# A Mamba and expert block on one core: the last backward pass taken one sequence at a time, and the side work placed anew

## The chip, the cores and the metric

The kernel runs on one core of a Trainium2 chip. The time is that of one execution on the device, in microseconds (us). The engines are named as in the profile: PE is TensorE, DVE is VectorE, ACT is ScalarE, POOL is GpSimd, and SP is the queue that issues the DMAs.

## What is computed

Sixteen sequences of 256 tokens with 128 features go through one block. The core of the reference, cut to what matters here:

```python
h = _layernorm(x) * (1 + ca) + sa
# one direction; d_inner 256, d_state 16
u = silu(conv(xi) + convB);  dt, Bm, Cm = split(u @ xpW.T)
delta = softplus(dt @ dtW.T + dtB);  A = -exp(Alog)
def step(h, ins):                       # over the 256 tokens
    dA = exp(d_t[:, :, None] * A)
    h = h * dA + (d_t * u_t)[:, :, None] * B_t[:, None, :]
    y_t = einsum('bdn,bn->bd', h, C_t)
y = (y + u * Dp) * silu(z);  return y @ outW.T
# both directions, then the experts
x = x + ga * 0.5 * (y_fwd + flip(mamba_b(flip(h))))
h = _layernorm(x) * (1 + cb) + sb
x = x + gb * top2_of_8_experts(h)       # 128 -> 256 -> gelu -> 128, softmax over the two
```

## The kernel before

The sixteen sequences go through in eight chunks (NCH) of two sequences (CB), so a chunk is 512 tokens wide (CT). A chunk has 32 steps (NSTEP). Steps 0 to 15 are the forward direction, one step for each of the 16 states (NS). Steps 16 to 31 are the backward direction. A step works on 128 partitions of channels by 1024 elements: 2 halves of the channels (ND), 2 sequences, 256 tokens. It has five parts:

- SP loads one row of B and one of C, spread over all partitions (`load_b`, `load_c`), into rings of four.
- ACT makes `decay` = exp(delta times A) in PSUM, two activations of 510 elements, into a ring of two (`step`). It waits for the scan two steps before.
- POOL makes `drive` = du times B (`drive_step`), into a ring of four. The table `BESIDE` says how early: with the number b, drive t waits for hc t-b-2, so it starts together with scan t-b.
- DVE runs the scan over the tokens (`scan`, L893) and then, one step late, multiplies by C (`times_c`, L901), which gives `hc` in a ring of four.
- PE adds `hc` up in PSUM by eight transposes (`nsum`, L399). hc t waits for nsum t-4.

Everything else is side work: norms, projections, convolution, softplus, output projection, router and the eight experts. Beside the backward and forward steps of one chunk run the last stages of the chunk before and the first stages of the next one. Each engine runs one queue in order. The tables `PE_SIDE`, `ACT_SIDE`, `DVE_PRE`, `DVE_SIDE`, `POOL_SIDE` and `SP_SIDE` say behind which step each piece stands. In `PE_SIDE`, "convF0/1" means the piece convF0 in PSUM bank 1. A piece waits until the piece before it in its bank has been read (`wait_bank`, `emptied`). Names used below: ybF is the transposed output of the forward direction (`y_back`), convF and zF are the next chunk's convolution and gate branch, xdF its projection (L363), uF their silu on ACT, deB the delta of the backward direction, gapexp the exponential for the routing weights, routeB the DVE piece that waits for it, hid and eo the two layers of an expert (L433, L442), comb the weighted sum of them on DVE (L964, L966), attT and res the end of the attention part (L915), du the product of delta and u on POOL.

Chunk 0 has no side work of a chunk before it, chunks 2 to 6 are one rolled loop, and chunk 7 has none of a next chunk. After step 31 of chunk 7 comes an ending with nothing beside it: gate, `y_back`, output projection, attention scaling, residual, norm, router, and eight experts for 512 tokens, one after the other.

Of the kernel before, what the change touches and what calls it, by code (L numbers as in the profile page):

```python
# [69 lines left out]
EVERY = [use for use, _ in PE_ORDER]  # L70


def emptied(use, i):

    c = i - 1
    if use.startswith("gr"):
        return "gb_s", int(use[2:]) + 1
# [40 lines left out]
def build(nc, x_l, modpack, wpack, bc_rows, out_l):  # L118
    ctx = ExitStack()
    with ctx:  # L120
# [85 lines left out]
        acc = sb("acc", [P, TT, DM])  # L206

# [980 lines left out]
```

## Time and profile before

| | us |
|---|---|
| median of three runs | 1286.88 (1285.58 to 1291.25) |
| the profiled execution | 1287.36 |
| its span, first to last instruction | 1285.5 |
| scan 0 of chunk 7 to the end of the last hc | 1087.1 to 1230.4 |
| ending, from the last hc to the end of the span | 55.1 |

The time of an execution is 1.9 us above its span. In the timeline a row that carries "[5.04 <-PE yT L399]" says that the engine sat idle 5.04 us before it, and what ended the idle time. The chain of waits lists what the end of the kernel hung on, piece by piece; "issue" in it is time in which the engine waited for nothing that the profile shows.

### The profile page before, as it was taken

Reading aid. Unit: us, or ns where it says so; the run is one execution under the profiler, and the core shown is the slowest. Engines: PE = TensorE matmul, PEld = TensorE weight load, DVE = VectorE, ACT = ScalarE, POOL = GpSimd, SP = SyncE. Lnnn points to the kernel's source line nnn. Section 1 sums busy time; section 2 is a strip of 40 time slices with the busy share of each in tenths; the row PEclk is TensorE's granted clock in tenths of the full one; section 3 lists DMA queues with packets and bytes.
Section 4 is the critical chain, followed back from the end, with each engine's and each line's share of the span. In section 5 each row is a group of like instructions: output and inputs, shape, how many; then the busy total and the mean of one; then the engine's idle time right before and its main releaser. Section 6 shows DMA issues by size and latency. Waiting matters only on the chain.

```text
span 1285.5 us, 16751 instructions
## 1 busy us (share of the span) xinstructions
PE 962.1 (75%) x5088; PEld 692.6 (54%) x5088; DVE 1100.9 (86%) x1166; ACT 877.5 (68%) x1284; POOL 776.0 (60%) x354
## 2 busy tenths in 40 slices
PE   6676657778776987778786786778877797766768
PEld 4365444646555564646545464565645566454546
DVE  1779799879989798898898798897998979999933
ACT  5574647868676884968668685877848687685523
POOL 0585685656775575756765658665768558567510
PEclk9777769989889998889998898898987899998889
DMA  4254343334244342533333332443325334344300
GB/s 176 69 159 117 112 146 109 105 127 125 89 154 117 102 130 79 168 96 121 114 108 122 123 116 93 123 130 116 122 76 176 96 101 141 111 123 134 87 17 9
DMA packets 78444, 146.01 MB, mean 114 GB/s; under 512 B 8880, under 2 KB 8880, under 8 KB 78256
## 3 DMA queue, kind: packets, MB, share of 16 engines
q1 hardware_dynamic: 78384, 145.34, 36.8%
q8 instruction: 21, 0.34, 0.1%
q14 instruction: 39, 0.32, 0.1%
HBM read 142.16 MB, written 3.15 MB: 113 GB/s over the span
## 4 chain that ended last, share of the span: by engine, by line
DVE 27%; issue 27%; PE 22%; ACT 20%; DVEq 1%; DMA 1%; POOL 1%; ACTq 0%; SPq 0%; POOLq 0%
DVE hc L901 14%; PE bank L348 7%; ACT decay L673 6%; DVE state L893 6%; ACT L673 4%; PE bank L442 4%; PE yT L399 3%; DVE acc L966 3%; PE bank L433 2%; PE decay L433 1%; PE bank L407 1%; ACT szT L616 1%; ACT g L728 1%; ACT xn L698 1%; PE bank L381 1%
## 5 line engine op out<-in xcount | busy, mean ns | idle before, releaser
L1089 POOL TENSOR_TENSOR drive<-du,b_sb 128x1024 f32<-128x1024 f32 x256 | 682.0, 2686 | 357.6 <-DVE hc L901 303.6
L893 DVE TENSOR_TENSOR_SCAN state<-decay,drive 128x1024 f32<-128x1024 f32 x256 | 585.4, 2287 | 70.0 <-ACT decay L673 33.7
L901 DVE TENSOR_TENSOR hc<-state,c_sb 128x1024 f32<-128x1024 f32 x256 | 401.0, 1567 | 38.6 <-PE yT L399 37.8
L673 ACT ACTIVATE decay<-delta,amat 128x510 f32<-128x510 f32 x512 | 330.5, 681 | 138.0 <-DVE state L893 137.0
L399 PE MATMUL yT<-wt,hc 128*128 128x128 f32 x2048 | 294.6, 303 | 98.7 <-DVE hc L901 98.5
L399 PEld LDWEIGHTS yT<-wt,hc 128*128 128x128 f32 x2048 | 268.7, 159 | 133.2 <-DVE hc L901 106.6
L348 PE MATMUL bank<-hT,wconv 128*128 128x512 f32 x256 | 141.6, 715 | 4.7 <-ACT y L681 4.7
L433 PE MATMUL bank<-h2T,wt 128*128 128x512 f32 x224 | 117.2, 635 | 37.1 <-DVE acc L964 21.7
L442 PE MATMUL bank<-wt,g 128*128 128x128 f32 x960 | 122.4, 285 | 25.7 <-ACT g L728 23.0
L442 PEld LDWEIGHTS bank<-wt,g 128*128 128x128 f32 x960 | 115.9, 199 | 42.0 <-ACT g L728 34.8
L348 PEld LDWEIGHTS bank<-hT,wconv 128*128 128x128 f32 x256 | 58.8, 237 | 78.8 <-issue 71.3
L673 ACT ACT_TABLE_LOAD x72 | 92.4, 1283 | 1.3
L1077 POOL TENSOR_TENSOR du<-delta,u 128x1024 f32<-128x1024 f32 x15 | 38.6, 2571 | 79.5 <-DVE wexp L950 74.5
L433 PEld LDWEIGHTS bank<-h2T,wt 128*128 128x128 f32 x224 | 36.3, 193 | 75.1 <-ACT g L718 28.9
L966 DVE SCALAR_TENSOR_TENSOR acc<-bank,wexp,acc 128x128 f32<-128x128 f32 x212 | 59.3, 340 | 8.8 <-PE bank L442 8.3
L718 ACT COPY g<-bank 128x512 f32<-128x512 f32 x56 | 32.7, 585 | 41.6 <-PE bank L433 41.6
L610 ACT ACTIVATE u<-bank,wt 128x512 f32<-128x512 f32 x32 | 21.9, 687 | 52.3 <-PE bank L348 52.2
L356 PE MATMUL bank<-wt,hT 128*128 128x256 f32 x128 | 38.5, 427 | 23.7 <-ACT sp_r L641 11.4
L681 ACT COPY y<-bank 128x512 f32<-128x512 f32 x32 | 17.8, 582 | 49.1 <-PE bank L407 49.1
L407 PE MATMUL bank<-wt,gT 128*128 128x128 f32 x128 | 24.6, 337 | 33.3 <-DVE gT L910 22.4
L337 PE MATMUL bank<-wt,xn 128*128 128x128 f32 x60 | 16.2, 422 | 40.4 <-ACT szT L616 32.2
L356 PEld LDWEIGHTS bank<-wt,hT 128*128 128x128 f32 x128 | 23.9, 202 | 38.4 <-ACT szT L616 13.8
(138 smaller groups left out, 1029.7 us busy)
## 6 DMA issues: line engine op xcount, KB each, us to landing
b_sb<-bc_rows SPq DMA_DIRECT2D x256, 256.0 KB, 3.4
c_sb<-bc_rows SPq DMA_DIRECT2D x256, 256.0 KB, 3.6
wt<-wpack SPq DMA_DIRECT2D x1, 2304.0 KB, 12.2
x_in<-x_l SPq DMA_DIRECT2D x8, 256.0 KB, 4.2
x<-x_l SPq DMA_DIRECT2D x8, 256.0 KB, 2.7
out_l<-acc SPq DMA_DIRECT2D x8, 256.0 KB, 5.2
bc_rows<-xdbl SPq DMA_DIRECT2D x16, 64.0 KB, 1.9
wt<-wpack SPq DMA_DIRECT2D x1, 966.0 KB, 6.8
```

What stands on the lines that cost most here:

```text
L348: last = nc.tensor.matmul(dst, wconv[:, d, j, k * P:(k + 1) * P], hT[:, :, at:at + SEQ], start=(j == 0), stop=(j == TAPS - 1))
L356: last = nc.tensor.matmul(dst[:, h * DI:(h + 1) * DI], hT[:, b, at:at + P], inw[:, d, DI:2 * DI], start=True, stop=True)
L399: last = nc.tensor.matmul(yT[:, s, k * P:(k + 1) * P], hc[:, n % HB, k, s * P:(s + 1) * P], ident, start=False, stop=(n == NS - 1 and k == ...
L407: last = nc.tensor.transpose(dst[:, s * P:(s + 1) * P], gT[:, s, k * P:(k + 1) * P], ident)
L433: nc.tensor.matmul(dst, w1[:, e, k * P:(k + 1) * P], h2T[:], start=True, stop=True).then_inc(h_full, 1)
L442: mm = nc.tensor.matmul(dst[:, s * DM:(s + 1) * DM], g[:, e % GB, k, s * P:(s + 1) * P], w2[:, e, k, :], start=(k == 0), stop=(k == KF - 1))
L673: nc.scalar.activation(seqs(decay, r)[:, k, :, here], delta[:, d, k, :].rearrange("p (b t) -> p b t", b=CB)[:, :, here], ACT.Exp, scale=am ...
L893: nc.vector.tensor_tensor_scan(state[:, n % SB, :][:, rng], decay[:, n % DRING, :][:, rng], drive[:, r, :][:, rng], 0.0, ALU.mult, ALU.add ...
L901: nc.vector.tensor_tensor(hc[:, n % HB].rearrange("p k (b t) -> p k b t", b=CB), seqs(state, n % SB), c_sb[:, n % CRING, :].rearrange("p ( ...
L966: nc.vector.scalar_tensor_tensor(out=acc[:, s, :], in0=part, scalar=wexp[:, s, e:e + 1], in1=acc[:, s, :], op0=ALU.mult, op1=ALU.add).then ...
L1077: nc.gpsimd.tensor_tensor(du[:, d], delta[:, d], u[:, d], ALU.mult).then_inc(du_done, 1)
L1089: nc.gpsimd.tensor_tensor(seqs(drive, r), du[:, d].rearrange("p k (b t) -> p k b t", b=CB), b_sb[:, r, :].rearrange("p (b t) -> p b t", b= ...
```

## The change

There are two parts. First, all side tables and `BESIDE` have new contents, for all eight chunks, and the wait of POOL for the routing weights ("routed") is gone. Second, chunk 7 has tables of its own (`PE_LAST` and so on), and its backward steps are cut another way. Steps 16 to 23 now do the first sequence alone, two states in a step, and steps 24 to 31 the second sequence alone. A step stays 1024 elements wide: 2 states, 2 channel halves, 256 tokens. ACT makes its decay with four activations of 255 elements, since the scale differs by state. SP loads two half rows in place of one whole row. The stages that follow for the first sequence (gate to router, pieces tgate0 to trt0) stand beside steps 24 to 31, and the ending interleaves the first sequence's experts with the second sequence's stages, in halves of 256 tokens. Eight PSUM areas are used in turn; a gelu covers both halves of an expert's hidden layer.

```diff
-BESIDE = {0: "3", 1: "2", 7: "1", 8: "1", 9: "3", 10: "1", 11: "1", 12: "3", 13: "3", 16: "1", 17: "2", 18: "1", 19: "3", 20: "1", 21: "3", 22: "1", 23: "3", 24: "3", 25: "1", 26: "2", 27: "1", 28: "3", 29: "3", 30: "1", 31: "3"}
+BESIDE = {0: "3", 2: "2", 3: "3", 4: "2", 5: "2", 6: "2", 7: "3", 8: "2", 9: "3", 10: "3", 11: "3", 12: "3", 13: "3", 14: "2", 15: "2", 16: "2", 17: "1", 18: "2", 19: "2", 20: "2", 21: "2", 22: "3", 23: "1", 24: "1", 25: "1", 26: "2", 27: "2", 28: "1", 29: "2", 30: "3", 31: "1"}
-POOL_SIDE = {5: "finish", 7: "root", 15: "routed duB", 31: "duF"}
+POOL_SIDE = {5: "finish", 9: "root", 15: "duB", 31: "duF"}
-SP_SIDE = {0: "x_in", 6: "x1", 7: "rowsB", 15: "store", 28: "rowsF"}
+SP_SIDE = {7: "x1", 8: "x_in", 9: "store", 13: "rowsB", 27: "rowsF"}
+DVE_PRE_LAST = {1: "gateB", 17: "gateF", 25: "tgate0"}
+DVE_LAST = {5: "res", 11: "routeA routeB", 13: "comb0", 16: "comb1", 23: "comb2 comb3", 27: "comb4 comb5", 28: "tres0", 31: "tra0 comb6 comb7"}
+POOL_LAST = {5: "finish", 9: "root", 14: "duB", 30: "troot0"}
...
+            def pair_row(m, c_rows):
+                b, n = m // (NS // 2), m % (NS // 2) * 2 + (NS if c_rows else 0)
+                return bc_rows[1, n:n + 2, b * SEQ:(b + 1) * SEQ].unsqueeze(0).to_broadcast([P, 2, SEQ])
...
+                if half:
+                    b, n0 = n // (NS // 2), n % (NS // 2) * 2
+                    for j in range(2):
+                        for k in range(ND):
+                            nc.scalar.activation(pairs(decay, r)[:, j, k, here], delta[:, d, k, b * SEQ:(b + 1) * SEQ][:, here],
+                                                 ACT.Exp, scale=amat[:, d, k, n0 + j:n0 + j + 1]).then_inc(decay_done, 1)
+                    return
...
+            def t_expert_out(dst, b, e):
+                pe.wait_ge(tg_s, NE * b + e + 1)
+                for h in range(2):
+                    for k in range(KF):
+                        mm = nc.tensor.matmul(dst[:, h * DM:(h + 1) * DM], hidden_t[e % 4][:, k, h * P:(h + 1) * P],
+                                              w2[:, e, k, :], start=(k == 0), stop=(k == KF - 1))
+                mm.then_inc(te_full, 1)
...
+            def t_gelu(src, b, e):
+                act.wait_ge(th_full, NE * b + e + 1)
+                if NE * b + e >= 4:
+                    act.wait_ge(te_full, NE * b + e - 3)
+                nc.scalar.activation(hidden_t[e % 4], src.rearrange("p (k t) -> p k t", k=KF), ACT.Gelu).then_inc(tg_s, 1)
```

What moves in the queues is seen best in three places.

The first is PE around step 16 of a chunk, where the next chunk's convolution stands. L407 is `y_back`, L348 the convolution, L356 the gate branch z, L363 the projection xd, L391 the skip term and L399 `nsum`. Before:

```order
L399 MATMUL yT<-wt,hc 128x128 x16
L407 MATMUL bank1<-wt,gT 128x128 x8
L348 MATMUL bank1<-hT,wconv 128x512 x4
L348 MATMUL bank0<-hT,wconv 128x512 x4
L356 MATMUL bank1<-wt,hT 128x256 x4
L363 MATMUL bank0<-u,wt 40x512 x2
L391 MATMUL yT<-wt,uD 128x128 x8
L399 MATMUL yT<-wt,hc 128x128 x24
```

And after (L527, L404, L412, L447, L455 and L419 are the same pieces):

```order
L527 MATMUL bank0<-wt,gT 128x128 x8
L404 MATMUL bank1<-hT,wconv 128x512 x4
L404 MATMUL bank0<-hT,wconv 128x512 x4
L412 MATMUL bank1<-wt,hT 128x256 x2
L412 MATMUL bank0<-wt,hT 128x256 x2
L447 MATMUL yT<-wt,uD 128x128 x8
L455 MATMUL yT<-wt,hc 128x128 x8
L419 MATMUL bank1<-u,wt 40x512 x2
L455 MATMUL yT<-wt,hc 128x128 x24
```

The projection xd now stands behind the first nsum of the backward direction, the two gate branches use both banks, and the convolution no longer follows `y_back` in the same bank.

The second is ACT from the end of step 12, where the routing weights are made. L645 is the copy of delta (deB0, deB1), L712 gapexp, L722 and L728 the gelu of an expert. Before:

```order
L673 ACTIVATE decay<-delta,amat 128x2x255 x4
L722 ACT_TABLE_LOAD
L722 ACTIVATE g<-g 128x1024
L645 COPY delta<-bank1 128x512
L645 COPY delta<-bank0 128x512
L712 ACT_TABLE_LOAD
L712 ACTIVATE gap_e<-gap 128x4
L673 ACTIVATE decay<-delta,amat 128x2x255 x2
```

And after (L824 is the decay, L788 the copy, L863 gapexp, L873 and L879 the gelu):

```order
L824 ACTIVATE decay<-delta,amat 128x2x255 x2
L788 COPY delta<-bank1 128x512
L824 ACTIVATE decay<-delta,amat 128x2x255 x2
L863 ACTIVATE gap_e<-gap 128x4
L788 COPY delta<-bank0 128x512
L873 ACT_TABLE_LOAD
L873 ACTIVATE g<-g 128x1024
L879 ACTIVATE g<-bank1 128x512
```

gapexp moves behind the decay of step 14, and on DVE the piece that waits for it, routeB, moves from step 14 to step 12.

The third is PE in the ending. L414 is the output projection, L337 a transpose, L433 and L442 an expert's two layers, L428 the router. Before:

```order
L407 MATMUL bank1<-wt,gT 128x128 x4
L414 MATMUL decay<-y2,wt 128x512 x4
L337 MATMUL decay<-wt,att 128x128 x4
L337 MATMUL decay<-wt,xn2 128x128 x4
L433 MATMUL decay<-h2T,wt 128x512 x2
L428 MATMUL bank0<-wt,h2T 128x8 x4
L433 MATMUL decay<-h2T,wt 128x512 x2
L442 MATMUL yT<-wt,g 128x128 x8
```

And after (L477 `y_back`, L485 output projection, L512 and L520 an expert's layers for one sequence):

```order
L467 MATMUL yT<-wt,hc 128x128 x8
L512 MATMUL yT<-hT,wt 128x256 x2
L512 MATMUL decay<-hT,wt 128x256 x2
L520 MATMUL decay<-wt,u 128x128 x4
L477 MATMUL decay<-wt,gT 128x128 x4
L512 MATMUL decay<-hT,wt 128x256 x2
L520 MATMUL bank0<-wt,u 128x128 x4
L485 MATMUL yT<-y2,wt 128x256 x4
L512 MATMUL bank1<-hT,wt 128x256 x2
```

Experts of the first sequence stand between the second sequence's stages.

## Rows read from the trace of the kernel before

**Rows 1.** The page, part 1: busy us, share of the span and instructions of each engine.

```profile
PE 962.1 (75%) x5088; PEld 692.6 (54%) x5088; DVE 1100.9 (86%) x1166; ACT 877.5 (68%) x1284; POOL 776.0 (60%) x354
```

**Rows 2.** Windows: us, busy us (instructions) by engine, clock, DMA; chunks 4, 5, 7, then the ending.

```profile
636.20:789.10 152.90, 116.31 (x628) 82.28 (x628) 135.96 (x143) 110.88 (x161) 97.51 (x42) 0.91 0.37 116
789.10:939.40 150.30, 118.02 (x628) 85.46 (x628) 135.91 (x143) 110.89 (x161) 97.50 (x42) 0.89 0.39 118
...
1087.10:1230.40 143.30, 99.80 (x549) 73.05 (x548) 136.09 (x136) 86.62 (x126) 86.31 (x40) 0.88 0.35 106
1230.40:1248.90 18.50, 7.66 (x33) 4.32 (x33) 3.47 (x14) 4.58 (x10) 4.41 (x8) 0.84 0.09 29
1248.90:1285.50 36.60, 31.22 (x168) 22.27 (x168) 12.70 (x57) 12.22 (x19) 0.00 (x0) 0.92 0.02 8
```

**Rows 3.** Groups of DVE instructions in chunk 4: busy us, mean ns, idle before them.

```profile
L893 DVE TENSOR_TENSOR_SCAN state<-decay,drive 128x1024 f32<-128x1024 f32 x32 | 73.2, 2286 | 11.0 <-ACT decay L673 6.1 <-POOL drive L1089 2.9
L901 DVE TENSOR_TENSOR hc<-state,c_sb 128x1024 f32<-128x1024 f32 x32 | 49.6, 1551 | 5.0 <-PE yT L399 5.0
```

**Rows 4.** Timeline of DVE in chunk 4: start, us, instruction, idle time before it.

```profile
654.01 2.29 DVE L893 TENSOR_TENSOR_SCAN state<-decay,drive 128x1024 f32<-128x1024 f32 x1 [1.46 <-ACT decay L673]
...
681.93 2.29 DVE L893 TENSOR_TENSOR_SCAN state<-decay,drive 128x1024 f32<-128x1024 f32 x1 [2.72 <-ACT decay L673]
...
731.61 2.29 DVE L893 TENSOR_TENSOR_SCAN state<-decay,drive 128x1024 f32<-128x1024 f32 x1 [1.90 <-ACT decay L673]
738.94 1.23 DVE L901 TENSOR_TENSOR hc<-state,c_sb 128x1024 f32<-128x1024 f32 x1 [5.04 <-PE yT L399]
```

**Rows 5.** The chain of waits at the loop's end (start, us, what).

```profile
785.91 2.90 issue
```

**Rows 6.** Timeline of PE in chunk 4, steps 16 to 20.

```profile
721.40 10.12 PE L348 MATMUL bank<-hT,wconv 128*128 128x512 f32 x16 [0.68 <-ACT y L681]
...
733.96 1.13 PE L356 MATMUL bank<-wt,hT 128*128 128x256 f32 x4 [1.57 <-ACT szT L616]
735.02 1.91 PE L363 MATMUL bank<-u,wt 128*40 128x512 f32 x4
```

**Rows 7.** Timeline of ACT at the same place.

```profile
728.12 0.69 ACT L610 ACTIVATE u<-bank,wt 128x512 f32<-128x512 f32 x1 [3.05 <-PE bank L348]
...
731.43 1.28 ACT L610 ACT_TABLE_LOAD   x1
732.73 0.69 ACT L610 ACTIVATE u<-bank,wt 128x512 f32<-128x512 f32 x1
```

**Rows 8.** Timelines of DVE and of POOL at the end of chunk 4.

```profile
776.90 1.20 DVE L901 TENSOR_TENSOR hc<-state,c_sb 128x1024 f32<-128x1024 f32 x1
...
780.41 3.31 DVE L901 TENSOR_TENSOR hc<-state,c_sb 128x1024 f32<-128x1024 f32 x1
...
777.04 5.59 POOL L1089 TENSOR_TENSOR drive<-du,b_sb 128x1024 f32<-128x1024 f32 x2 [0.24 <-DVE state L893]
```

**Rows 9.** Groups of the whole run, by form: ACT.

```profile
L673 ACT ACTIVATE decay<-delta,amat 128x510 f32<-128x510 f32 x512 | 330.5, 681 | 138.0 <-DVE state L893 137.0
...
L690 ACT ACTIVATE att<-bank,mods 128x256 f32<-128x256 f32 x14 | 5.9, 471 | 7.7 <-PE bank L414 7.7
```

**Rows 10.** The chain of waits in the ending.

```profile
1234.74 3.71 PE decay L414 x8
...
1255.53 1.78 PE yT L442 x16
1257.31 1.72 PE decay L433 x4
...
1276.55 3.59 PE bank L442 x32
```

**Rows 11.** The page, part 6: DMA issues, KB each, us to landing.

```profile
b_sb<-bc_rows SPq DMA_DIRECT2D x256, 256.0 KB, 3.4
c_sb<-bc_rows SPq DMA_DIRECT2D x256, 256.0 KB, 3.6
```

More of the change, by code:

```diff
@@ L55 @@
+ACT_SIDE = {3: "uB0", 4: "yB0 uB1", 5: "yB1", 6: "att xdB dtB0", 7: "dtB1 spBexp", 8: "xn2", 9: "zB0 zB1 gr0 xn1", 10: "mod2", 11: "spBadd mod1", 12: "raw0a spBln uDB raw0b", 13: "deB0", 14: "gapexp deB1 gelu0 gr1 gelu1a", 15: "gelu1b", 16: "raw2a gr2", 19: "gr3 yF0 raw2b yF1", 21: "uF0 uF1 zF0 zF1", 23: "xdF gelu2 gelu3a gelu3b", 24: "dtF0", 25: "dtF1 spFexp spFadd", 27: "raw4a raw4b gelu4 gelu5a gelu5b", 29: "spFln uDF", 31: "deF0 deF1 raw6a raw6b gelu6 gelu7a gelu7b"}
 DVE_PRE = {1: "gateB", 17: "gateF"}
-DVE_SIDE = {4: "ln1", 5: "res", 12: "routeA", 14: "routeB comb0", 16: "comb1", 24: "comb2", 25: "comb3", 27: "comb4", 28: "comb5", 31: "comb6 comb7"}
@@ L454, in wait_bank @@
             def wait_bank(of, use, i, skip, before):
-                order = [x for x in FILLS[of] if x not in skip]
+                order = [x for x in (LAST_FILLS if first_chunk(i - LC) else FILLS)[of] if x not in skip]
                 k = order.index(use)
-                last = emptied(order[k - 1], i) if k else before[of]
+                last = emptied(order[k - 1], i) if k else before.get(of)
                 if last:
@@ L560, in _ @@
                 iteration(i, last_fills(i - 1, ONCE), ONCE)
-            iteration(NCH - 1, last_fills(NCH - 2, ONCE), NEXT + ONCE)
-            nsum(NSTEP * NCH - 1, 2 * NCH - 1, NS - 1)
-            c, q = NCH - 1, 2 * NCH - 1
-            for last in last_fills(c, NEXT + ONCE).values():
-                pe.wait_ge(named[last[0]], last[1])
-            pe.wait_ge(scan_done, NSTEP * NCH)
-            for k in range(ND):
-                y_back(bank[str(k)], q, k)
-            outproj(free[0], c)
@@ L799, in iteration @@
                         skip_term(0, 0)
-                    for piece in ACT_SIDE.get(s, "").split():
-                        if piece not in skip:
+                    for piece in (ACT_LAST if last else ACT_SIDE).get(s, "").split():
+                        if piece[0] == "t":
+                            ending_piece(piece)
+                        elif piece not in skip:
                             side(piece, i)
@@ L986, in side, with iteration @@
                 else:
-                    combine(bank[bank_of["eo" + piece[4:]]], c, int(piece[4:]))
-            def iteration(i, skip, first=False):
+                    combine(bank[(last_bank_of if first_chunk(i - LC) else bank_of)["eo" + piece[4:]]], c, int(piece[4:]))
+            def iteration(i, skip, first=False, last=False):
                 for s in range(NSTEP):
@@ L992, in iteration @@
                     scan(t, 2 * i + s // NS, s // NS, s % NS, s if first else RING)
-                    for piece in DVE_PRE.get(s, "").split():
-                        if piece not in skip:
+                    for piece in (DVE_PRE_LAST if last else DVE_PRE).get(s, "").split():
+                        if piece[0] == "t":
+                            ending_piece(piece)
+                        elif piece not in skip:
                             side(piece, i)
@@ L997, in iteration @@
                         times_c(t - 1, 2 * i + (s - 1) // NS, (s - 1) % NS, s - 1 if first else HB)
-                    for piece in DVE_SIDE.get(s, "").split():
-                        if piece not in skip:
+                    for piece in (DVE_LAST if last else DVE_SIDE).get(s, "").split():
+                        if piece[0] == "t":
+                            ending_piece(piece)
+                        elif piece not in skip:
                             side(piece, i)
@@ L1132, in _ @@
             finish(NCH - 2)
-            root(NCH + 1, [1])
+            t_root(1)
 def kernel(**inputs):
```

451 lines of the change are left out of this document (366 added, 85 removed).

## The prediction

> **What bounds the kernel now.** I read the busy shares first, then windows cut at the chunks, then the waits inside one chunk, then the chain of the ending. DVE is busy for 86% of the span [rows 1]. In a chunk in the middle it is busy for 136 of 150 to 153 us [rows 2], so some 15 us of each chunk are waits. In chunk 4 they are few and large: 1.46, 2.72 and 1.90 us before scans that want their decay from ACT, 5.04 us before an hc that wants a free place in its ring, which PE's nsum gives [rows 4], and 2.90 us at the loop's end, which no engine explains and which the change leaves alone [rows 5]. A second loss sits inside the busy time. An hc takes 1.20 us alone and 3.31 us where POOL is in the middle of a drive [rows 8]. Over the 32 hc of a chunk the mean is 1.551 us [rows 3], so this costs 32 x 0.35 = 11.2 us. Both losses, 11.1 us of waits that can go and 11.2 us of slow hc, hang on where side work and drives stand, and that is what the new tables move. The ending is bounded otherwise. It takes 55.1 us after the last hc: first 18.5 us of a chain with PE busy for 7.7, then 36.6 us in which PE is busy for 31.2 [rows 2].
>
> **Part 1, steps 16 to 31 of a chunk.** In before, PE's order is y_back, convolution, z, z, xd and only then nsum. The convolution starts at 721.40 after waiting for the copy out of the same bank and takes 10.1 us. The second z waits 1.57 us, and xd [rows 6] can't run before the second uF, which ACT makes at 732.73, after a second table load for it [rows 7]. In after, the convolution doesn't wait for that copy (about 1.2 us earlier), both uF stand together behind decay 21 with one load, and xd (1.91 us) stands behind nsum 16. Following the queues from there, the second half of the convolution ends near 730.3, uF follows at 731, the last z at 732.3, the skip term (about 1.1 us) and nsum 16 (another 1.1) near 734.5. hc 20 stands ready at about 732.1, so 2.2 us of wait stay, where 1.90 + 5.04 = 6.94 are now: -4.7. Slow hc: a drive that starts together with a scan ends with it and costs nothing, and even a pair so aligned doesn't; it is one that follows others or du in a row that meets an hc, as at 777.04 [rows 8]. The old BESIDE rises by two (from 1 to 3) seven times in a chunk, the new one once, where the next chunk begins. Of the 5.4 us lost in these steps I keep two meetings, one at the product du and one at a row of three drives in steps 28 to 30, some 2.0 us: -3.4. Against that stand two new waits on ACT's queue: decay 24 comes behind three gelus of 1.28 + 1.06 + 1.2 us in step 23, +1.9, and comb6 and comb7 wait for experts whose hidden layers stand behind the copies of deF, now in step 31, +2.3. Together -3.9 us.
>
> **Part 2, steps 0 to 15.** What goes are the 1.46 and the 2.72 us, since the two uB, the two norms and the silu of z are spread over more steps, and some 4.2 of the 5.8 us of slow hc (du meets one still). What comes: the second uB needs its own table load, so decay 5 is late, +1.5. yB1 is a step later, so the output projection, attT and with them res are late, +2.0. And routeB now stands in DVE's step 12, while ACT makes gapexp only behind decay 14. DVE can't scan while it waits there; behind it are queued scan 13 and everything after. decay 14 waits for scan 12, so at best gapexp ends 2 us after that scan, with 1.2 us of hc under it, and I find ACT behind its time there (the softplus log with its two loads, the skip term), +3.0. With 0.4 for the router that is 6.9 us against 8.4, -1.5. x_in is loaded much later in the queue of SP, behind x1 and so behind POOL's finish; it lands about when ln1 wants it, and res waits behind ln1 anyway, so I cost it at nothing; uncovered it would be up to 1.5 us. The moved stores of the B and C rows and the dropped wait of POOL cost nothing, because the rings are three steps ahead.
>
> **Per chunk.** -3.9 - 1.5 = -5.4 us. These delays overlap (a late res hides a late decay), and when I follow one chunk from scan to scan with all of them in, scan 32 comes 4 us earlier, not 5.4. Chunk 0 has only part 1. I take **-3.5 us for each of seven chunks, -24.5**. Bounds for one chunk: -7 where the new waits of part 2 hide in each other, +2 where PE's clock, at half speed through part of these steps (mean 0.91 of the chunk, [rows 2]), makes them half as long again.
>
> **Part 3, chunk 7.** Its steps get work that stood in the ending: gate, residual, norm and routing of one sequence, about 0.65 + 1.7 + 1.5 = 3.8 us on DVE. Decay by four activations of 255 elements: no row shows the form. Below it is the cost of half a 510 row, 4 x 0.34 = 1.36 us, above it four times the 0.471 us of a 256 wide one from PSUM, 1.9 us [rows 9]; I take 1.7, nearer to the latter, against the 1.3 of two in a row now. That is 0.4 us of ACT in a step of over 3.5 us, hidden unless a gelu stands before it. Drive and hc read other patterns of the same size; I take them as unchanged. The half rows make DMA pieces of 1 KB for 2 KB. If each piece took as long as now, 3.4 us to land would be 6.8 [rows 11], still inside three steps of a ring: nothing. Part 2's gain and part 1's lack of a convolution are in here too. In all I take +6 us on the 143.3 of [rows 2], between 0 and +9.
>
> **Part 4, the ending.** An expert for 512 tokens takes PE 1.72 + 1.78 us [rows 10], so one for a single sequence 1.75. Fifteen hidden layers and sixteen output layers for one sequence are 27 us. Between them stands the second sequence's chain: nsum 1.0, y_back 0.5, output projection 1.7 to 1.9 (half of 3.71, [rows 10]), three small ones 1.3, in all some 5. The chain's own length, with gate, norm, POOL's root (2.4) and ACT's pieces, is about 17 us behind the last hc, and eight experts of the first sequence (14 us) cover all but 1.6 us of it. That gives 34.2 us for PE, then a combination of half width 0.6, the two last products 0.8, and 2.8 from there to the end of the span as now: 38.4, where 55.1 stand [rows 2]. I take **-16.6**, between -19 and -12: PE may run its first microseconds at half clock, as in [rows 10] it does not later.
>
> The Trainium skill (ScalarE: Activation LUTs, "What ACT_TABLE_LOAD costs") prices a switch of tables at about 1.28 us for the load and 1.38 more for a drain. In [rows 7] the load at 731.43 ends at 732.71 and the next activation starts at 732.73, so this trace shows no drain. The rolled chunk keeps its 22 loads and chunk 7 gets two more; by the skill's figure those would cost 5.3 us rather than 2.6, and the total would be at most 2.8 us higher, an estimate.
>
> **Sum.** 1287.4 (the profiled execution, 0.5 above the median) - 24.5 + 6 - 16.6 = **1252**. I give 1253.
>
> **The rivals.**
> A, only the end gains. The new waits of parts 1 and 2 eat what the old ones cost, so a middle chunk keeps its 151 us. For it speaks that routeB's wait is new, and that each queue now waits at other places which I follow. Against it, 6.94 us at one spot have a clear cause that goes. 1287.4 + 6 - 16.6 = 1277.
> B, the end gains little. Interleaving 256-wide pieces on PE puts each behind a gelu, a root or a combination on another engine; if the second sequence's chain isn't covered, the ending is 48 to 50 us. 1287.4 - 24.5 + 6 - 6 = 1263. That the change does not do what it says belongs here: tgate0 waits for a nsum that stands behind two hidden layers, and the overlap is then lost in part.
> C, the chunks gain more. All slow hc go and routeB's wait is short: -6 in each. 1287.4 - 42 + 6 - 16.6 = 1235.
> D, slower. One mechanism: DVE at routeB. gapexp stands on ACT behind decay 14, so the wait is at least as long as ACT is behind. If ACT comes to step 12 late by 5 us more than I find (its log, skip term and raw0b wait for PE, and PE for a bank that ACT empties), each of six chunks is 5 us longer than forecast, and the others keep part 2's new waits without part 1's gain: +3 in each of seven, 1287.4 + 21 + 6 - 16.6 = 1298. It decides from +1.5 us a chunk, where it cancels the end's gain.
>
> **Chances.** Forecast (1242 to 1262) 0.44, A 0.23, B 0.14, C 0.09, D 0.10. What a measurement of this kernel can tell from no change is about 0.5%, 6.4 us: faster means under 1280.5. Forecast, B, C and three quarters of A lie there: 0.84, of which I hold back 0.02. The rest of A and a mild D are within 0.5%, 0.09. Slower 0.09. The range from 1234 to 1283 leaves out D, the lower half of C and the upper edge of A.
>
> **What would show it.** Right: the wait of hc for PE near step 20 is 1 to 3 us, the mean hc in a middle chunk is 1.25 to 1.35 us, a wait of 2 to 4 us appears before the first routeB instruction (the gate after gap_e), middle chunks take 146 to 149 us, chunk 7 takes 147 to 151 to its last hc, and 37 to 41 us follow it. Wrong: a wait over 5 us at routeB or at res, hc still waiting 5 us for PE, a mean hc of 1.5 us, or idle gaps of PE above 4 us in all in the ending.

## The result, and the profile after

The changed kernel takes **1255.56 us** (median of 4 runs, 1254.65 to 1256.89) where the kernel before took 1287.8 beside it (4 runs, 1285.58 to 1291.25). The ratio is 0.9748, 95% interval 0.9724 to 0.9773. The profiled execution has a span of 1253.9 us for 1285.5. The busy shares, in the page's part 1, which answer to [rows 1]:

```profile
PE 932.9 (74%) x5128; PEld 691.3 (55%) x5128; DVE 1099.3 (88%) x1185; ACT 887.3 (71%) x1319; POOL 742.3 (59%) x360
```

DVE is as busy as before (1099.3 for 1100.9 us) in a span 31.6 us shorter: in sum, what went is waits. (An instruction that is held by another engine counts as busy.) The windows after, cut as in [rows 2] (chunks 3 to 7, then all that follows the last hc):

```profile
467.60:617.80 150.20, 113.36 (x628) 82.89 (x628) 136.80 (x143) 111.12 (x161) 92.35 (x43) 0.92 0.38 118
617.80:767.90 150.10, 113.37 (x628) 82.89 (x628) 136.33 (x144) 111.13 (x161) 92.35 (x43) 0.92 0.39 118
767.90:918.30 150.40, 111.85 (x628) 81.33 (x628) 137.01 (x143) 111.04 (x161) 92.67 (x43) 0.92 0.40 118
...
1064.60:1215.70 151.10, 110.00 (x591) 81.81 (x589) 140.32 (x158) 95.28 (x164) 85.39 (x46) 0.85 0.35 105
1215.70:1253.90 38.20, 31.84 (x216) 29.49 (x216) 15.67 (x68) 16.57 (x26) 4.03 (x8) 1.00 0.04 15
```

The time of a chunk runs from its first scan to that of the next, and the time of a step in the same way from scan to scan. In us, chunks 0 to 7 (chunk 7 to the end of its last hc) and the ending behind:

| | 0 | 1 | 2 | 3 | 4 | 5 | 6 | 7 | ending |
|---|---|---|---|---|---|---|---|---|---|
| before | 140.2 | 151.0 | 153.0 | 150.7 | 153.0 | 150.3 | 147.7 | 143.3 | 55.1 |
| after | 132.5 | 146.4 | 147.7 | 150.2 | 150.1 | 150.4 | 146.3 | 151.0 | 38.2 |

Chunks 0 to 6 gain 22.3 us (forecast 24.5), chunk 7 loses 7.7 (forecast 6), the ending gains 16.9 (forecast 16.6). Each sum is near its forecast, but not the spread of the first: chunk 0 gains 7.7 us for 3.5, chunk 1 4.6, and the five looped chunks 10.0 together, 2.0 each for 3.5. Of these 10.0, chunk 2 has 5.3 and chunk 4 has 2.9; chunks 3, 5 and 6 gain 1.8 together.

What a looped chunk did is in the groups of DVE instructions in chunk 4, which answer to [rows 3] (busy us, mean ns, idle before):

```profile
L1107 DVE TENSOR_TENSOR hc<-state,c_sb 128x1024 f32<-128x1024 f32 x32 | 44.1, 1378 | 0.1
L1172 DVE SCALAR_TENSOR_TENSOR acc<-bank,wexp,acc 128x128 f32<-128x128 f32 x28 | 7.9, 342 | 4.4 <-PE bank L559 4.3
...
L1154 DVE TENSOR_TENSOR pick<-pick 128x32 f32<-128x32 f32 x1 | 2.2, 2233 | 0.0
L1147 DVE TENSOR_SCALAR gate<-gap_e 128x4 f32<-128x4 f32 x1 | 1.7, 1722 | 0.8 <-ACT gap_e L863 0.8
L1136 DVE TENSOR_TENSOR gap<-top 128x4 f32<-128x4 f32 x1 | 1.4, 1420 | 0.0
...
L1065 DVE TENSOR_SCALAR var<-mv 128x8 f32<-128x8 f32 x1 | 1.0, 1024 | 0.1
```

The 5.04 us for which hc waited for PE are gone whole (idle 0.1), and the 32 hc take 44.1 us for 49.6. Against that, four instructions on a few numbers have become slow: gap, gate and pick belong to the routing, var to the norm. They took 0.19 (pick), 0.16 (gate), 0.15 (gap) and 0.40 us (var) in chunk 4 before; now they take 5.5 us more together. Beside them on the timeline, DVE first and POOL behind it:

```profile
670.11 1.42 DVE L1136 TENSOR_TENSOR gap<-top 128x4 f32<-128x4 f32 x1
...
676.11 1.72 DVE L1147 TENSOR_SCALAR gate<-gap_e 128x4 f32<-128x4 f32 x1 [0.80 <-ACT gap_e L863]
...
677.96 2.23 DVE L1154 TENSOR_TENSOR pick<-pick 128x32 f32<-128x32 f32 x1
...
669.14 2.37 POOL L1425 TENSOR_TENSOR drive<-du,b_sb 128x1024 f32<-128x1024 f32 x1 [4.74 <-DVE hc L1107]
675.45 2.36 POOL L1425 TENSOR_TENSOR drive<-du,b_sb 128x1024 f32<-128x1024 f32 x1 [3.94 <-DVE hc L1107]
677.76 2.39 POOL L1406 TENSOR_TENSOR du<-delta,u 128x1024 f32<-128x1024 f32 x1
```

Each ends 0.02 to 0.04 us behind the end of the POOL product beside it: gap at 671.53 (drive 671.51), gate at 677.83 (drive 677.81), pick at 680.19 (du 680.15). They don't run slowly, they are held. Step 12 with routeB takes 8.6 us for 3.5 of scan and hc. The Trainium skill (SBUF — State Buffer, "Who interferes with whom") says that a DVE instruction with two SBUF inputs contends with a GpSimd instruction that reads SBUF, that a tensor_scalar can contend too, in a two-port mode, and that of two that want the shared ports the one that issues first keeps the other out for its whole instruction. The trace agrees: pick, gap and hc, with two such inputs, and the tensor_scalars gate and var are held, while the statistics at 642.67 keep their 0.28 us each beside a drive.

What this costs is less than 5.5 us of a chunk, since a wait can lie under it. In chunk 2 of the same kernel gap, gate and pick take 0.15, 0.28 and 0.19 us, and DVE waits for ACT instead:

```profile
380.26 0.28 DVE L1147 TENSOR_SCALAR gate<-gap_e 128x4 f32<-128x4 f32 x1 [2.25 <-ACT gap_e L863]
```

That chunk takes 147.7 us, 2.4 to 2.7 less than chunks 3 to 5.

### The profile page after: what moved, and what is told of

Its sections match the earlier page's. It is cut to its first block, busy times and chain, and to the rows that moved or that the text cites. A ratio compares the mean times of both kernels' runs of the same rounds, so it can differ in the third digit from the quotient of the medians.

```text
span 1253.9 us, 16974 instructions
## 1 busy us (share of the span) xinstructions
PE 932.9 (74%) x5128; PEld 691.3 (55%) x5128; DVE 1099.3 (88%) x1185; ACT 887.3 (71%) x1319; POOL 742.3 (59%) x360
## 4 chain that ended last, share of the span: by engine, by line
PE 26%; DVE 21%; issue 20%; ACT 14%; POOL 2%; DMA 1%; DVEq 1%; ACTq 0%; POOLq 0%; SPq 0%
DVE hc L1107 8%; PE yT L455 7%; DVE state L1094 6%; ACT decay L824 5%; PE bank L553 5%; PE bank L559 4%; DVE acc L1172 3%; PE bank L404 2%; ACT L824 2%; PE bank L437 2%; DMA x_in<-x_l 1%; PE bank L419 1%; DVE hc L1103 1%; PE bank L412 1%; DVE pick L1154 1%
## 5 line engine op out<-in xcount | busy, mean ns | idle before, releaser
L1425 POOL TENSOR_TENSOR drive<-du,b_sb 128x1024 f32<-128x1024 f32 x240 | 603.2, 2528 | 417.3 <-DVE hc L1107 384.5
L824 ACT ACTIVATE decay<-delta,amat 128x510 f32<-128x510 f32 x480 | 309.9, 680 | 165.0 <-DVE state L1094 164.1
L1107 DVE TENSOR_TENSOR hc<-state,c_sb 128x1024 f32<-128x1024 f32 x240 | 337.3, 1405 | 1.8 <-PE yT L455 1.1
L455 PE MATMUL yT<-wt,hc 128*128 128x128 f32 x1920 | 276.8, 303 | 69.8 <-DVE hc L1107 69.6
L455 PEld LDWEIGHTS yT<-wt,hc 128*128 128x128 f32 x1920 | 251.6, 159 | 113.8 <-DVE hc L1107 80.1
L404 PE MATMUL bank<-hT,wconv 128*128 128x512 f32 x256 | 123.7, 633 | 0.7 <-issue 0.7
L559 PE MATMUL bank<-wt,g 128*128 128x128 f32 x880 | 108.4, 277 | 17.8 <-ACT g L879 12.8
L559 PEld LDWEIGHTS bank<-wt,g 128*128 128x128 f32 x880 | 102.3, 192 | 27.8 <-ACT g L879 20.3
L404 PEld LDWEIGHTS bank<-hT,wconv 128*128 128x128 f32 x256 | 50.8, 207 | 57.6 <-issue 57.2
L1420 POOL TENSOR_TENSOR drive<-du,b_sb 128x1024 f32<-128x1024 f32 x16 | 39.4, 2480 | 29.7 <-DVE hc L1103 24.9
L527 PE MATMUL bank<-wt,gT 128*128 128x128 f32 x120 | 21.3, 304 | 36.5 <-DVE gT L1116 18.0
L527 PEld LDWEIGHTS bank<-wt,gT 128*128 128x128 f32 x120 | 13.8, 151 | 55.7 <-ACT u L753 24.7
L393 PE MATMUL bank<-wt,xn 128*128 128x128 f32 x60 | 13.3, 363 | 36.7 <-ACT szT L759 36.6
L412 PE MATMUL bank<-wt,hT 128*128 128x256 f32 x128 | 33.5, 392 | 8.6 <-ACT u L753 8.6
L426 PE MATMUL bank<-dtwb,xdbl 9*128 9x256 f32 x128 | 34.7, 401 | 3.6 <-ACT xdbl L776 3.6
```

The lines of the kernel that those rows point to most:

```text
L404: last = nc.tensor.matmul(dst, wconv[:, d, j, k * P:(k + 1) * P], hT[:, :, at:at + SEQ], start=(j == 0), stop=(j == TAPS - 1))
L412: last = nc.tensor.matmul(dst[:, h * DI:(h + 1) * DI], hT[:, b, at:at + P], inw[:, d, DI:2 * DI], start=True, stop=True)
L455: last = nc.tensor.matmul(yT[:, s, k * P:(k + 1) * P], hc[:, n % HB, k, s * P:(s + 1) * P], ident, start=False, stop=(n == NS - 1 and k == ...
L559: mm = nc.tensor.matmul(dst[:, s * DM:(s + 1) * DM], g[:, e % GB, k, s * P:(s + 1) * P], w2[:, e, k, :], start=(k == 0), stop=(k == KF - 1))
L824: nc.scalar.activation(seqs(decay, r)[:, k, :, here], delta[:, d, k, :].rearrange("p (b t) -> p b t", b=CB)[:, :, here], ACT.Exp, scale=am ...
L1107: nc.vector.tensor_tensor(hc[:, n % HB].rearrange("p k (b t) -> p k b t", b=CB), seqs(state, n % SB), c_sb[:, n % CRING, :].rearrange("p ( ...
```

## Experiments

### The two halves of the change

`end_only` keeps the new last chunk and ending and takes the seven tables of the looped chunks (PE_SIDE, ACT_SIDE, DVE_PRE, DVE_SIDE, POOL_SIDE, BESIDE, SP_SIDE) from before. `loop_only` is the kernel before with the seven new tables. The last table stands for all; `loop_only` has it the other way round.

```diff
...
-SP_SIDE = {7: "x1", 8: "x_in", 9: "store", 13: "rowsB", 27: "rowsF"}
+SP_SIDE = {0: "x_in", 6: "x1", 7: "rowsB", 15: "store", 28: "rowsF"}
```

> The new last chunk and the new ending, with the old side tables and the old BESIDE for chunks 0 to 6. Theory (the two parts add up): chunks 0 to 6 as in the kernel before, chunk 7 longer by 6 to 8 us and the ending 38 us after the last hc, so 1287.8 + 7 - 17 = 1278, between 1275 and 1281. Rival (the new tables are what lets the sequences be split, the old BESIDE collides with four decays in a step): chunk 7 longer by 12 us or more and the total at 1283 or above.

Measured: 1285.77 us, ratio 0.9968 (0.9946 to 0.999). The ending is 38.2 us, as in the changed kernel. Chunk 7 takes 158.3 us, 15 more than before, where it takes 151.0 with the new tables ahead of it. Its first half is 79.9 us for 73.5 in the changed kernel, with waits of 4.09 us for a decay at scan 9, 2.35 at the residual and 4.18 at comb0. The rival's two numbers hold, but not its reason: steps 16 to 31, those with four decays in a step, take 78.4 us for 77.6, and the loss stands in steps 0 to 15. PE_LAST and ACT_LAST meet another BESIDE there, and another chunk before them; which of the two does the harm was not separated. With the old tables the new end is worth about 4 us in all.

> The new side tables and BESIDE alone, the last chunk not split, with the old ending of 55 us. Theory (additive): chunks 0 to 6 shorter by 22 us together as in the changed kernel, chunk 7 unchanged within 2 us, 1287.8 - 22 = 1266, between 1263 and 1268. Rival (part of the gain of the loop is a phase of PE's clock or of the rings that the last chunk sets up or ends): outside of 1261 to 1270.

Measured: 1269.61 us, ratio 0.9835 (0.9809 to 0.986). The theory's range ended at 1268 and the rival's began at 1270, so neither is borne out by the total. Chunks 0 to 6 gain what the theory said: chunks 1 to 6 take 146.3 to 150.3 us as in the changed kernel. Chunk 7 takes 145.0, the ending 58.0, 2.9 more than before with the ending's own code unchanged. The granted clock is lower in its last part, 0.85 in 39.5 us where [rows 2] has 0.92 in 36.6:

```profile
1228.60:1268.10 39.50, 33.38 (x168) 23.39 (x168) 12.70 (x57) 12.87 (x21) 0.00 (x0) 0.85 0.02 7
```

So the new form of chunk 7 costs 151.0 - 145.0 = 6.0 us beside the same tables, and the rest of the 7.7 is the tables' own, 1.7. From here to the changed kernel the new end brings 14 us, from the kernel before only about 4. Of the 10 us between them, 7.3 are chunk 7 (158.3 for 151.0) and 2.9 the longer old ending. The halves of the change are not independent.

### Was the wait of hc for PE worth its length?

`xd_behind` is the kernel before with one of the new table's moves: the projection xd stands behind nsum 16.

```diff
...
-zF1/1 xdF/0", 19
+zF1/1", 17: "xdF/0", 19
...
```

> The kernel before with one piece moved: PE's xdF goes from step 16 to step 17, behind nsum 16. Theory (the 5.04 us that hc 20 waits are PE's queue, of which xd is 1.91 us): that wait falls to about 3.1 us in each of chunks 0 to 6, 13 us in all, 1275. The gain may be less where ACT's xdbl, now 1 us later, delays its gelus. Rival (the place is bound by ACT's two uF and their table loads, which also delay decay 21 by 1.90): the wait of hc for PE shrinks but the scans behind wait for their decay instead, and the total stays above 1283.

Measured: 1292.6 us, ratio 1.0017 (0.9987 to 1.0047). The wait fell from 5.04 to 3.04 us, as both expected, and the total shows nothing of it. In the profiled execution chunks 0 to 6 gain 1.9 us of the 13. In chunk 4, steps 20 to 24 took 5.3 + 8.7 + 3.5 + 3.5 + 4.4 us before and take 4.3 + 7.4 + 3.5 + 3.7 + 6.5 now, 25.4 both times. The hc behind the shorter wait meet drives, whose times hang on earlier hc, and the 32 hc cost 51.0 us in the chunk for 49.6. In step 24 one meets the second drive of a row, where it took 1.22 us before:

```profile
744.23 3.31 DVE L901 TENSOR_TENSOR hc<-state,c_sb 128x1024 f32<-128x1024 f32 x1
```

In steps 16 to 31 of chunks 2 to 6 the hc cost 7.1 to 8.3 us above 1.20 each, for 5.4 to 5.5 before. The rival's total came, but not by its way: scan 21 waits 0.86 us for its decay, for 1.90. A wait taken away moves the later meetings.

### The meetings of DVE and POOL

`drive_early` releases the drives of steps 14 and 15 one hc sooner in the changed kernel. Nothing moves on DVE.

```diff
 BESIDE = {
...
-14: "2", 15: "2",
+14: "3", 15: "3",
...
```

> The changed kernel with BESIDE 3 in place of 2 at steps 14 and 15, so that drives 14 and 15 run beside scans 11 and 12. Theory (the small routing instructions of DVE with their inputs in SBUF, gap 1.42, gate 1.72 and pick 2.23 us in chunk 4 against 0.15 to 0.19 in the kernel before, are held up by the drive and the du that POOL runs at that moment): they fall back to under 0.3 us each, hc of these steps stay at 1.2, and each of chunks 1 to 7 gets 2 to 5 us shorter, 1230 to 1242 in all. Rival (they wait on each other or on ACT, and POOL is innocent): the three stay long, no change within 3 us. Second rival: they get short, but DVE then waits for the next expert or for gapexp instead and the time stays over 1250.

Measured: **1241.73 us**, ratio 0.9617 (0.9593 to 0.964). The total lies at the upper edge of the theory's range. gate and pick are back at 0.17 and 0.19 us, but gap stays at 1.04 in chunk 4, chunk 7 gains nothing, and chunks 0 and 2 lose 2.0 and 2.5. Step 12 takes 5.0 us in chunks 3 and 5, but 7.1 to 7.8 in chunks 2, 4 and 6. There, in chunk 4, wexp on DVE comes 0.03 us behind the start of du on POOL:

```profile
671.99 2.37 DVE L1156 TENSOR_TENSOR wexp<-pick,gate 128x32 f32<-128x32 f32 x1
...
671.96 2.35 POOL L1406 TENSOR_TENSOR du<-delta,u 128x1024 f32<-128x1024 f32 x1 [5.27 <-ACT delta L788]
```

In chunk 3 it comes 0.36 us ahead of du and takes 0.19. A third of a microsecond decides over two.

`route_late` moves the other side: routeB back to step 14, POOL untouched.

```diff
...
-11: "routeA", 12: "routeB", 14: "comb0"
+11: "routeA", 14: "routeB comb0"
...
```

> The changed kernel with one move on VectorE: the second half of the routing (routeB) stands at step 14 ahead of comb0, as in the kernel before, and not at step 12, where its four small instructions meet a drive product and du on GpSimd (gate 1.72 and pick 2.23 us for 0.16 and 0.19). Nothing is moved on GpSimd. Theory (small VectorE instructions are held for as long as the GpSimd product beside them lasts, so place decides): step 12 to 13 falls from 8.6 to 3.5 us, step 14 gains 1.0 us of routing, and comb1 waits for TensorE up to 1.1 us longer since comb0 is later; net 2.9 us for each of chunks 1 to 6 (2 for chunk 2), 1239 us (1234 to 1245). Rival (the routing is slow wherever it stands, or comb0's lateness carries on to the experts behind it): 1250 to 1260, with steps 14 to 16 longer by 4 us or more.

Measured: 1240.7 us, ratio 0.9616 (0.9581 to 0.9651). Step 12 is 3.5 us, step 14 7.4 for 4.4, step 16 in looped chunks 4.9 to 6.3 for 5.0 to 6.3. It wins as much as moving the drives does. gate meets a product at its new place too (2.31 us), but pick no longer does, and the 0.80 us of wait for gap_e is gone. Two moves, on two engines, remove the same loss; that makes the meeting the cause, and not the drive or the place of either. Both come to 2.3 to 2.5 us in the mean of chunks 1 to 6, the size by which chunk 2 of the changed kernel was already shorter.

`xin_early` issues x_in at step 0, as before.

```diff
-SP_SIDE = {7: "x1", 8: "x_in", 9: "store",
+SP_SIDE = {0: "x_in", 7: "x1", 9: "store",
...
```

> The changed kernel with one move on SyncE: the load of the next chunk's x_in is issued at step 0, as in the kernel before, and not at step 8. In the changed kernel's chunk 4 it is issued at 637.22, lands 5.43 us later, and VectorE waits 0.51 us for it at step 5 (first waited statistics of ln1). Theory (the late load costs what it shows, and no more): 0.5 us in each of chunks 1 to 6, so 3 us of 1255.6, 1252.5 us (1251 to 1255), the wait for the DMA gone. Rival (the time taken from step 5 moves the drives against the small instructions and is lost there, as with the convolution piece moved in the kernel before): 1255 to 1258, with steps 11 to 13 longer than 15 us.

Measured: 1256.11 us, ratio 0.9743 (0.9708 to 0.9779), no difference from the changed kernel. The wait of 0.51 us is gone and step 5 still takes 10.2 us, since var, at the end of the same row of small instructions, is held to the end of the second drive whenever it comes. The theory of 3 us fell. The rival's time came, but not by its way: nothing was lost later, the time never left step 5.

`three_moves` has these three edits together.

> The changed kernel with three moves at once: the drives of steps 14 and 15 released one step sooner, routeB at step 14, x_in issued at step 0. Theory (what stands beside what decides, and each move takes away a meeting or a wait of its own): from 1241.7 with the drives alone, step 12 to 13 falls from 6.4 us in the mean to 3.5 (-2.9), routeB and comb1 take back 2.1, x_in gives 0.5; net -1.3 us for six chunks, 1234 us (1228 to 1240). Rival (the moves overlap in what they win, and comb0's lateness is all that stays): 1241 to 1247.

Measured: 1241.22 us, ratio 0.9622 (0.9588 to 0.9657). The rival holds: no better than either alone. gate takes 0.16 us and pick 0.19 in every looped chunk, and step 12 is 3.5 us, but steps 13, 14 and 16 take 4.3, 5.3 and 6.2 for 3.7, 4.4 and 4.4 in chunk 3 of `drive_early`.

`gap_first` is `drive_early` with gap_e a place sooner on ACT.

```diff
...
-13: "deB0", 14: "gapexp deB1 gelu0 gr1 gelu1a"
+13: "gapexp deB0", 14: "deB1 gelu0 gr1 gelu1a"
...
```

> The kernel with the drives of steps 14 and 15 one step sooner, and one move more, on ScalarE: the exponential of the routing gap (gap_e) stands at step 13 ahead of the delta pieces and not at step 14. In the kernel with the early drives alone VectorE waits 0.96 us for gap_e at step 12, and the last small instruction (wexp) then starts at 671.99, 0.03 us behind the start of du on GpSimd, and takes 2.37 us; the odd chunks, where it comes just ahead of du, have 5.0 us for that step and the even ones 7.2. Theory (the alternation is that meeting, and being a microsecond earlier takes the routing clear of du in every chunk): step 12 to 13 falls to 4.0 to 4.4 us in all chunks, step 16 to 4.4; 1241.7 less 3 x 4 and 3 x 1 = 1227 us (1223 to 1233). Rival (du, which waits for the same engine, moves with it, or the alternation has another cause): 1236 to 1243.

Measured: **1232.76 us**, ratio 0.9563 (0.9547 to 0.9579), the fastest of all and within the theory's range. The groups of its chunk 4:

```profile
L1065 DVE TENSOR_SCALAR var<-mv 128x8 f32<-128x8 f32 x1 | 1.3, 1304 | 0.1
...
L1136 DVE TENSOR_TENSOR gap<-top 128x4 f32<-128x4 f32 x1 | 0.8, 764 | 0.0
...
L1154 DVE TENSOR_TENSOR pick<-pick 128x32 f32<-128x32 f32 x1 | 0.2, 191 | 0.0
L1156 DVE TENSOR_TENSOR wexp<-pick,gate 128x32 f32<-128x32 f32 x1 | 0.2, 191 | 0.0
...
L1147 DVE TENSOR_SCALAR gate<-gap_e 128x4 f32<-128x4 f32 x1 | 0.2, 171 | 0.0
```

Step 12 is 4.1 to 4.2 us in each looped chunk, the alternation is gone from it, and the routing is held for nothing but gap. Of the 14.7 us forecast 9.0 came. Step 16 takes 4.4 us, as forecast, in chunk 3 alone. Behind step 12, in chunk 4, steps 14 and 15 take 4.9 and 4.6 us for 4.4 and 3.5, and scan 16 waits 1.18 us for its decay.

### Step 5

`drive7_late` (the changed kernel) releases the drive of step 7 behind the hc of step 5, which it ran into (3.12 us for 1.20).

```diff
 BESIDE = {
...
-7: "3",
+7: "1",
...
```

> The changed kernel with one move on GpSimd: the drive product of step 7 is released one hc after the others (behind the hc of step 5, not behind that of step 3), so it no longer runs beside the hc of step 5, which takes 3.12 us for 1.19 there in chunk 4. Theory (what GpSimd runs beside the hc decides): hc at step 5 back to 1.2 us, and var (1.02 us, held to the end of a drive at 647.01) held to the end of the drive before; step 5 to 6 falls from 10.2 to 8.3 us in each of chunks 2 to 7, 1.9 x 6 = 11, 1244 us (1240 to 1249). Rival (three drives then stand in a row behind that hc, the third meets the hc of step 6 or holds var as long as before, and the time is only moved): 1253 to 1258.

Measured: 1257.19 us, ratio 0.9764 (0.9743 to 0.9785). Step 5 of chunk 4 on DVE, then POOL:

```profile
639.25 1.20 DVE L1107 TENSOR_TENSOR hc<-state,c_sb 128x1024 f32<-128x1024 f32 x1
642.07 0.87 DVE L1054 BATCH_NORM_STATS2 stats<-x_in 128x6 f32<-128x128 f32 x4 [1.61 <-DMA x_in<-x_l]
...
643.69 0.69 DVE L1121 TENSOR_TENSOR x<-bank,x 128x512 f32<-128x512 f32 x1 [0.33 <-PE bank L393]
...
645.83 1.71 DVE L1065 TENSOR_SCALAR var<-mv 128x8 f32<-128x8 f32 x1
...
640.53 6.98 POOL L1425 TENSOR_TENSOR drive<-du,b_sb 128x1024 f32<-128x1024 f32 x3 [1.63 <-DVE hc L1107]
```

The hc is back at 1.20 us. 1.10 us more of waiting for x_in, 0.33 for PE and 0.69 more of var take its 1.9 us whole: the rival holds, and step 5 takes 10.6 us for 10.2. var is again held, now to the end of the third drive (647.54, drive 647.51), so what the late x_in costs by itself isn't seen here either.

`all_placed` is `gap_first` with this drive moved too.

> The changed kernel with the three moves together: drives of steps 14 and 15 sooner, gap_e at step 13, the drive of step 7 later. Theory (each takes away a meeting at its own place, steps 5, 11, 12, so they add): 1227 - 11 = 1216 us (1212 to 1226). Rival (the meetings are tied to each other through the order of the drives, and the gains do not add): 1228 to 1242.

Measured: 1237.72 us, ratio 0.9601 (0.9584 to 0.9617), 5 us slower than without it. The rival holds, the gains do not add. Some 1.5 us of the 5 are the ending, 39.7 us for 38.2, at a granted clock of 0.94 for 1.00. `step5_clear` then goes after what took the place of the slow hc in `drive7_late`: it issues x_in at step 0 and takes one drive out of the row that held var.

```diff
-POOL_SIDE = {5: "finish", 9: "root",
+POOL_SIDE = {5: "finish", 8: "root",
...
-7: "3", 8: "2", 9: "3",
+7: "1", 8: "2", 9: "2",
...
-SP_SIDE = {7: "x1", 8: "x_in", 9: "store",
+SP_SIDE = {0: "x_in", 7: "x1", 9: "store",
...
```

The lines left out hold the two moves of `gap_first`, and "root" at step 8 in chunk 7 too.

> The kernel with the early drives of steps 14 and 15 and the early gap_e (1232.8 us), and at step 5: the drive of step 7 behind the hc of step 5, the drive of step 9 behind the hc of step 6 with the square roots of the norms ahead of it on GpSimd, and x_in issued at step 0. With the drive of step 7 moved alone, hc at step 5 fell from 3.12 to 1.20 us, but three waits took its place: x_in 1.61 us, the transposed attention output (TensorE) 0.33 us, and var held 1.72 us to the end of the third drive in a row at 647.51. Theory (these three now set the step, and two of them are taken away here): the transposes bound x at 6.6 us behind the scan, then 2.1 us of statistics and 0.5 of var and its neighbours, step 5 to 6 about 9.1 us for 10.4; 1.3 x 6 = 8 us, 1225 us (1220 to 1230). Rival (VectorE is then only earlier at something else, steps 6 to 16 take it back, as the transposes and deltas come from engines that do not move): 1231 to 1238.

Measured: 1238.62 us, ratio 0.9606 (0.9576 to 0.9636): the rival's case, 0.6 us above its range. Step 5 fell to 9.1 us in chunks 4 to 6, as forecast, with a wait of 2.04 us for the transposes now ending last. Step 8 took it back, 5.6 us for 3.6, since POOL now does three drives in a row from 643.24 to 651.19:

```profile
643.24 7.95 POOL L1425 TENSOR_TENSOR drive<-du,b_sb 128x1024 f32<-128x1024 f32 x3
...
648.97 3.29 DVE L1107 TENSOR_TENSOR hc<-state,c_sb 128x1024 f32<-128x1024 f32 x1
```

### What bounds the ending

`thin_end` halves the output product of the last sequence's experts.

```diff
+kf = KF if b == 0 else KF // 2
...
-for k in range(KF):
+for k in range(kf):
...
```

> The changed kernel with a thinner ending: the output product of the last sequence's eight experts contracts over two of the four hidden slices only, so half of that product is left out (4 of 8 matmuls a piece, 0.44 us of 0.89 by the pitch of the pieces at granted clock 1.00). Theory (the ending is bound by TensorE, whose pieces stand end to end apart from waits of 0.64 and 1.60 us, and ScalarE and VectorE follow at 0.60 us a piece): after the last hc 38.2 us less 8 x 0.44 = 34.7 us (34.2 to 35.5), in the profiled execution. Rival (the chain of the last sequence through norm, routing and softmax, or the combines behind the experts, bounds the ending): 37 us or more.

Measured in one profiled execution: the ending falls from 38.2 to 35.6 us (last hc ends at 1217.23, span 1252.8). That is 2.6 us of the 3.5 expected, just outside the range and far from the rival's 37. The last product of PE ends 3.0 us nearer to the last hc, and 0.4 more is lost behind it. TensorE bounds the ending, with DVE's combinations close behind: their gap per expert went from 1.15 to 0.70 us. In the changed kernel PE stands still twice, behind the copy of y and behind the second sequence's norm:

```profile
1222.26 1.99 PE L485 MATMUL yT<-y,wt 128*128 128x256 f32 x8 [0.64 <-ACT y L883]
...
1231.34 0.41 PE L499 MATMUL yT<-wt,xn 128*128 128x128 f32 x2 [1.60 <-ACT xn L893]
```

## Why the prediction was right, and where it was not

The total (1253 forecast, 1255.56 measured) came true, and the three sums are near it. The ending came for its reason. The first sum, -22.3 us for -24.5, is in good part luck: the looped chunks gained 7.5 us less than forecast, and chunks 0 and 1, put at the same 3.5, gained 5.3 more. Of the six signs of being right, two came (chunk 7 and the length of the ending). The wait of hc for PE near step 20 was 0.1 us and not 1 to 3, the mean hc 1.378, the wait at routeB 0.80 (2.25 in chunk 2), and chunks 3 to 5 took 150.1 to 150.4 us. By its steps:

- **Ending.** Right, and for its reason: -16.9 us for -16.6. An expert of one sequence costs PE 0.86 + 0.89 = 1.75 us, as forecast. The second sequence's chain leaves PE idle for 1.60 us at the norm, where the forecast said 1.6, and for 0.64 more behind the copy of y. PE's last product ends 34.15 us behind the last hc, for 34.2; but the terms that the forecast gives for its 34.2 come to 33.6, so the 0.64 it left out closes that gap by chance. The granted clock there is 1.00, where [rows 2] had 0.84 and 0.92. This is a part of the gain that no term stands for. `route_late` and `all_placed` have the same ending at 0.94, and it takes 1.5 us more (the row is that of `route_late`). `thin_end` shows PE as the bound.

```profile
1199.40:1239.10 39.70, 33.52 (x216) 30.84 (x216) 15.71 (x69) 16.57 (x26) 4.11 (x8) 0.94 0.04 14
```

- **Chunk 7.** +7.7 us for +6. The decay form is priced well: four activations of 255 take 4 x 0.462 = 1.85 us of ACT beside an estimate of 1.7 (its mean in the ACT groups is in the row below). What I took as hidden "unless a gelu stands before it" isn't, and a gelu does: scan 22 waits 2.01 us for such a decay, which stands behind gelus that wait 2.96 and 1.11 us for PE, and behind a table load of 1.28 us.

```profile
1165.81 2.29 DVE L1094 TENSOR_TENSOR_SCAN state<-decay,drive 128x1024 f32<-128x1024 f32 x1 [2.01 <-ACT decay L820]
...
L820 ACT ACTIVATE decay<-delta,amat 128x255 f32<-128x255 f32 x64 | 26.5, 462 | 5.5 <-DVE state L1094 5.4
```

- **Chunks, part 1.** Steps 16 to 31 of chunk 4 gain 3.2 us (79.2 to 76.0) for 3.9 forecast. Of 6.94 us of waits at scan 21 and hc 20, 0.35 stay (forecast 2.2). The slow hc cost 2.6 us for 5.4 (forecast 2.0). The new waits are 1.14 us at decay 24 (forecast 1.9) and 1.53 + 1.01 at comb6 and comb7 (forecast 2.3). Not priced were the wait of comb1 for its expert in step 16, 1.75 us, and the turn of the loop, which the forecast left alone and which takes some 0.4 us more there. In the five looped chunks the gain of these steps is 2.8 us in the mean.
- **Chunks, part 2.** This is the step that failed: "6.9 us against 8.4, -1.5". Steps 0 to 15 of chunk 4 took 73.8 us and take 74.1. Over the five looped chunks the mean is a loss of 0.8 us, and only chunk 2 gains. The 1.46 and 2.72 us went as said, the slow hc fell from 5.8 to 3.1 us (forecast 1.6), and three of the four new waits were priced too high: decay 5 costs 0.27 for 1.5, res nothing for 2.0, the wait at routeB 0.80 for 3.0. What ate that was not priced at all: the small instructions of norm and routing beside POOL's products, +5.5 us in a chunk. I had costed what a drive does to an hc and not what it does to an instruction on four numbers. `drive_early` and `route_late` each win back 14 to 15 us by moving one side of the meeting, 2.4 us a chunk, as a part of the 5.5 lies over waits. The total stood all the same because waits priced too high by 5.4 us hid what was not priced. Chunk 0 has the same drives and no routing, and its steps 0 to 15, for which no gain was forecast, gained 4.2 us.
- **Slow hc.** A mean of 1.378 us for 1.25 to 1.35. Some 5.7 us of a chunk stay; the meeting at step 5 behind POOL's finish, 1.9 us, is one that I had not seen.
- **x_in at nothing.** Right on the time, for a reason in part other than mine: `xin_early` shows that it costs nothing because var is held by POOL to the same moment. The 1.5 us given as its price uncovered is not shown: the wait is 1.61 us long in `drive7_late`, but var is held there as well, and with x_in early in `step5_clear` the wait for the transposes, 2.04 us, stands in its place.
- **The rivals.** That the loop and the end could gain apart from each other, as A and B have it, was wrong as a picture: the new end with the old tables is worth 4 us, since chunk 7 takes 158.3. For D, the wait at routeB was 0.80 us and not 8. But the place was the dear one, 8.6 us for that step, through another mechanism.

Open is why the looped chunks of one kernel differ by up to 5 us with the same instructions (150.2 and 145.1 us for chunks 2 and 3 of `drive_early`). The meeting with du explains step 12 there; what sets the phase from chunk to chunk was not tried.

## What to carry to other kernels

Where two engines share a port, count meetings, not work: read beside every small instruction what the other engine is in the middle of, since it is held to that one's end, and a third of a microsecond at one meeting was worth two here. A gain at one meeting is real only when the next ones have been followed; here removals of 2.0, 1.9 and 1.3 us at one place each came back within a few steps, and two removals of 14 us were the same 14 us. Read the granted clock beside an ending before you count its gain. And a table written for the last round of a loop is worth its price only behind the rounds it was written for.

## What the runs showed of the hardware that I had not expected

- An instruction of 0.15 to 0.2 us on 4 to 32 numbers takes up to 2.37 us beside a product of 128x1024 on GpSimd, and ends 0.02 to 0.05 us behind it in the rows above. Statistics, maxima and index searches on one SBUF input beside the same product keep their 0.15 to 0.3 us.
- It works the other way too. GpSimd's newton product at 649.41 in the changed kernel takes 1.12 us for 0.20, beside an hc that began at 649.28, and ends 0.06 us behind it:

```profile
649.28 1.19 DVE L1107 TENSOR_TENSOR hc<-state,c_sb 128x1024 f32<-128x1024 f32 x1
649.41 1.12 POOL L1378 TENSOR_TENSOR newton<-newton,varh 128x8 f32<-128x8 f32 x1
```

- At the four turns of the rolled loop DVE stands idle for 3.64 to 3.93 us between the last combination and the next scan, for 2.64 to 3.33 before ([rows 5] has the longest piece of one, 2.90). After the change the profile shows no releaser for it. What makes it longer was not tried.
- The same ending of 216 products takes 38.2 us at a granted clock of 1.00 and 39.7 at 0.94.
